# Late adapter gathers issued at once, the down adapter used later, and small adapter rows loaded once

## The edit

GpSimd no longer waits for pieces 7 and 9: all late gathers follow the second one. The split of the down adapter moves behind piece 11 on ScalarE and behind the third product on VectorE, and the two products that use it move behind the first down pair on TensorE. The adapter term of gate/up chunk 1 moves ahead of piece 6's products. The rows of layers 1, 2 and 3 are loaded as 32 rows instead of 96 or 98; VectorE copies them to the other blocks. The bias of layer 3 has a load and a split of its own. The diff, without the host's tables and the smaller waits:

```diff
 GATHERS = ("gu_a", "gu_b", "down_a", "down_b", "l1_a", "l1_b", "l2_a", "l3_a", "l3_b")
 BLOCK = 32
 ROWS, L3_ROWS = 3 * BLOCK, 3 * BLOCK + 2
-ROWS_OF = {"gu_a": P, "gu_b": BLOCK, "down_a": P, "down_b": BLOCK, "l1_a": P, "l1_b": ROWS, "l2_a": P, "l3_a": P,
-           "l3_b": L3_ROWS}
+ROWS_OF = {"gu_a": P, "gu_b": BLOCK, "down_a": P, "down_b": BLOCK, "l1_a": P, "l1_b": BLOCK, "l2_a": P, "l3_a": P,
+           "l3_b": BLOCK}
 G = len(GATHERS)
 GU_A = 2 * KT * RANK
 
...
     down_tail = dram("down_tail", [TAIL, HID])
     l2_w = dram("l2_w", [KT // 2, P, 2 * HID])
     l3_w = dram("l3_w", [KT // 2, P, 2 * HID])
-    l2_b = dram("l2_b", [ROWS, HID])
+    l2_b = dram("l2_b", [BLOCK, HID])
+    l3_bias = dram("l3_bias", [2, HID])
     tables = {
         "gu_a": dram("gu_a", [N_L0 * P, GU_A]),
         "down_a": dram("down_a", [N_L0 * P, DOWN_A_COLS]),
...
 
             for n in range(15):
                 piece(n)
+                if n == 5:
+                    sp.dma_start(l3_b_raw[ROWS:L3_ROWS, :], l3_bias).then_inc(bias_landed, 16)
             sp.dma_start(w_raw[0:TAIL, TAIL_AT:TAIL_AT + HID], down_tail).then_inc(tail_landed, 16)
             piece(15)
             piece(16)
...
             pool.wait_ge(index_ready, 1)
             gather("gu_a", gu_a_raw[:, :])
             gather("gu_b", gu_b_raw[:, :])
-            pool.wait_ge(w_landed[7], 16)
             gather("down_a", down_a_raw[:, :])
             gather("down_b", w_raw[TAIL:P, TAIL_AT:TAIL_AT + HID])
             gather("l1_a", l1_a_raw[:, :])
             gather("l1_b", l1_b_raw[:, :])
-            pool.wait_ge(w_landed[9], 16)
             gather("l2_a", l2_a_raw[:, :])
             gather("l3_a", l3_a_raw[:, :])
-            gather("l3_b", l3_b_raw[:, :])
+            gather("l3_b", l3_b_raw[0:BLOCK, :])
 
         @block.scalar
         def _(act):
...
             unit_hi(8, None)
             act_hi_part(0, CHUNK_TILES[0])
             unit_hi(9, None)
-            a_hi("down_a", down_a_cols, down_a_raw[:, 0:(FT - 1) * RANK], RANK)
             unit_hi(10, None)
             silu(1)
             act_hi_part(1, CHUNK_TILES[1])
+            act.wait_ge(bias_landed, 16)
+            copy(l3_b_rows[ROWS:L3_ROWS, :], l3_b_raw[ROWS:L3_ROWS, :]).then_inc(bias_hi, 1)
             unit_hi(11, None)
+            a_hi("down_a", down_a_cols, down_a_raw[:, 0:(FT - 1) * RANK], RANK)
             silu(2)
             unit_hi(12, None)
             act.wait_ge(act_transposed, CHUNKS)
...
             nc.scalar.activation(act_tail[TAIL:P, :], low("down", slice(0, BLOCK)), ACT.Copy,
                                  scale=L0_SCALE).then_inc(down_t_ready, 1)
             unit_hi(14, None)
-            b_hi_rows(gathered["l1_b"], l1_b_rows[:, :], l1_b_raw[:, :])
+            b_hi_rows(gathered["l1_b"], l1_b_rows[0:BLOCK, :], l1_b_raw[:, :])
             unit_hi(15, 0)
             unit_hi(15, 1)
             a_hi("l2_a", l2_a_cols, l2_a_raw[:, :], RANK2)
...
             def unit_lo(*u):
                 dve.wait_ge(w_hi, UNIT_N[u])
                 lo(split_unit(1, u), raw_unit(u), split_unit(0, u)).then_inc(w_lo, 1)
+
+            def b_copy(landed, dst, raw):
+                dve.wait_ge(landed, 16)
+                nc.vector.tensor_copy(dst, raw).then_inc(b_copied, 1)
 
             def a_copies(table, cols, raw):
                 dve.wait_ge(gathered[table], 16)
...
             unit_lo(8, None)
             act_lo_part(0, CHUNK_TILES[0])
             unit_lo(9, None)
-            a_lo("down", down_a_cols, down_a_raw[:, 0:(FT - 1) * RANK], RANK)
             unit_lo(10, None)
             product(1)
             act_lo_part(1, CHUNK_TILES[1])
             unit_lo(11, None)
             product(2)
+            a_lo("down", down_a_cols, down_a_raw[:, 0:(FT - 1) * RANK], RANK)
+            dve.wait_ge(bias_hi, 1)
+            lo(l3_b_rows[ROWS:ROWS + 1, :], l3_b_raw[ROWS:ROWS + 1, :],
+               l3_b_rows[ROWS:ROWS + 1, :]).then_inc(bias_ready, 1)
             unit_lo(12, None)
             act_lo_part(2, CHUNK_TILES[2][:2])
             unit_lo(13, None)
             a_copies("l1_a", l1_a_cols, l1_a_raw[:, :])
             unit_lo(14, None)
+            b_copy(gathered["l1_b"], l1_b_rows[BLOCK:2 * BLOCK, :], l1_b_raw[:, :])
             dve.wait_ge(b_hi, B_N["l1"])
-            lo(l1_b_rows[2 * BLOCK:ROWS, :], l1_b_raw[0:BLOCK, :], l1_b_rows[0:BLOCK, :]).then_inc(b_ready, 1)
+            lo(l1_b_rows[2 * BLOCK:ROWS, :], l1_b_raw[:, :], l1_b_rows[0:BLOCK, :]).then_inc(b_ready, 1)
             unit_lo(15, 0)
             unit_lo(15, 1)
             a_lo("l2", l2_a_cols, l2_a_raw[:, :], RANK2)
...
             unit_lo(17, 1)
             for h in range(2):
                 x_lo_half(X_N["x1"][h], X1_T[h], 2 * h)
+            for block in (1, 2):
+                b_copy(l2_b_landed, l2_b_rows[block * BLOCK:(block + 1) * BLOCK, :], l2_b_raw[:, :])
             dve.wait_ge(b_hi, B_N["l2"])
-            lo(l2_b_rows[ROWS:P, :], l2_b_raw[0:BLOCK, :], l2_b_rows[0:BLOCK, :]).then_inc(b_ready, 1)
+            lo(l2_b_rows[ROWS:P, :], l2_b_raw[:, :], l2_b_rows[0:BLOCK, :]).then_inc(b_ready, 1)
             dve.wait_ge(t_hi, T_HI_N["l2"] - 1)
             nc.vector.scalar_tensor_tensor(
                 out=t_l2[2 * BLOCK:ROWS, :], in0=low("l2", slice(0, BLOCK)), in1=t_l2[0:BLOCK, :].bitcast(F32),
...
             unit_lo(19, 0)
             x_lo_half(X_N["x2"][1], X3_T[1], 2)
             unit_lo(19, 1)
+            b_copy(gathered["l3_b"], l3_b_rows[BLOCK:2 * BLOCK, :], l3_b_raw[0:BLOCK, :])
             dve.wait_ge(b_hi, B_N["l3"])
-            lo(l3_b_rows[2 * BLOCK:ROWS + 1, :], l3_b_raw[2 * BLOCK:ROWS + 1, :],
-               l3_b_rows[2 * BLOCK:ROWS + 1, :]).then_inc(b_ready, 1)
+            lo(l3_b_rows[2 * BLOCK:ROWS, :], l3_b_raw[0:BLOCK, :], l3_b_rows[0:BLOCK, :]).then_inc(b_ready, 1)
             dve.wait_ge(t_hi, T_HI_N["l3"] - 1)
             lo(t_l3[mid, :], low("l3", slice(0, BLOCK)), t_l3[0:BLOCK, :]).then_inc(t_ready, 1)
             dve.wait_ge(resid_done, RESID_N["l3"])
...
                     at = SPLIT_AT[n] + 2 * i * width
                     for x_part in ((0,) if w_part else (0, 1)):
                         for dst, col in ((gate_bank(c), at), (up_bank(c), at + width)):
-                            mm(dst, x_hl[:, x_part, tile(k)], w_hl[:, w_part, col:col + width],
-                               start=(k == 0 and w_part == 0 and x_part == 0))
-
-            def gate_up_lora(c):
+                            last = mm(dst, x_hl[:, x_part, tile(k)], w_hl[:, w_part, col:col + width],
+                                      start=(k == 0 and w_part == 0 and x_part == 0))
+                return last
+
+            def gate_up_lora(c, last=True):
                 pe.wait_ge(t_ready, T_N["up"])
-                pe.wait_ge(b_copied, c + 1)
+                pe.wait_ge(b_copied, B_COPIED_N[f"gu{c}"])
                 pe.wait_ge(b_ready, B_N[f"gu{c}"])
                 mm(gate_bank(c), t_gu[0][:, :], gu_b_chunk(gu_b_rows, slice(0, ROWS), c))
-                mm(up_bank(c), t_gu[1][:, :], gu_b_chunk(gu_b_rows, slice(0, ROWS), c)).then_inc(gate_up_done, 1)
+                up = mm(up_bank(c), t_gu[1][:, :], gu_b_chunk(gu_b_rows, slice(0, ROWS), c))
+                if last:
+                    up.then_inc(gate_up_done, 1)
 
             def act_transpose(c):
                 pe.wait_ge(product_done, c + 1)
...
             gu_exact(4)
             gu_exact(5)
             gate_up_lora(0)
+            gate_up_lora(1, last=False)
             pe.wait_ge(x_lo, X_N["x"])
             gu_split(6, 0)
             gu_split(6, 1)
...
             act_transpose(0)
             gu_split(7, 1)
             gu_split(8, 0)
-            gu_split(8, 1)
-            gate_up_lora(1)
+            gu_split(8, 1).then_inc(gate_up_done, 1)
             gu_split(9, 0)
             gu_split(9, 1)
-            down_low(0)
             gu_split(10, 0)
             act_transpose(1)
             gu_split(10, 1)
             gate_up_lora(2)
-            down_low(1)
             down_pair(11)
             act_transpose(2)
+            down_low(0)
+            down_low(1)
             down_pair(12)
             down_low(2)
             down_pair(13)
...
             pair(W3[1], 0, (1,), None, (0,))
             pair(W3[1], 0, (0,), None, (1,))
             pe.wait_ge(ones_ready, 1)
+            pe.wait_ge(bias_ready, 1)
+            pe.wait_ge(b_copied, B_COPIED_N["l3"])
             pe.wait_ge(b_ready, B_N["l3"])
             pe.wait_ge(t_hi, T_HI_N["l3"])
             pe.wait_ge(t_ready, T_N["l3"])
```

More of the change, by code:

```diff
@@ L102, in lora_chain_program @@
         "l3_a": dram("l3_a", [N_L3 * P, KT * RANK]),
-        "l3_b": dram("l3_b", [N_L3 * RANK + 1, HID]),
+        "l3_b": dram("l3_b", [N_L3 * RANK, HID]),
     }
@@ L147, in lora_chain_program @@
         gu_b_rows = sb("gu_b_rows", [ROWS, FFN], F32R)
-        l1_b_raw = sb("l1_b_raw", [ROWS, HID])
+        l1_b_raw = sb("l1_b_raw", [BLOCK, HID])
```

(30 more changed lines are left out.)

## The computation

```python
def lora_add(base, inp, A, B):            # L0, F = 1376, rank 16, scale 0.5
    t = einsum('bri,bni->bnr', A[idx], inp)
    return base + einsum('bor,bnr->bno', B[idx], t) * SCALE
gate = lora_add(x @ W_gate.T, x, A_gate, B_gate)
up   = lora_add(x @ W_up.T,   x, A_up,   B_up)
act  = silu(gate) * up
x = x + lora_add(act @ W_down.T, act, A_down, B_down)   # L0
x = x + (x @ B1[idx].T) @ A1[idx].T                     # L1, rank 16
x = x + x @ W2.T + (x @ A2[idx]) @ B2.T * 0.5           # L2, rank 32, B2 shared
x = x + x @ W3.T + bias + (x @ A3[idx].T) @ B3[idx].T   # L3, rank 16
```

## The kernel as it stood

| | |
|---|---|
| time, median of 3 runs | 61.72 us (61.5 to 61.78) |
| profiled execution | 61.09 us, span 59.3 us on its slowest core (58.2 to 59.3) |
| PE matmul | 50.5 us busy, 85% |
| VectorE (DVE) | 33.5 us, 57% |
| ScalarE (ACT) | 29.3 us, 49% |
| GpSimd (POOL) | 11.0 us, 19% |
| DMA | 12.31 MB, mean 208 GB/s over the span |
| granted TensorE clock | 1.000 on core 3, the core shown |

### Its profile

How to read it: one execution, slowest core, us unless ns; L and a number is a source line. 1 busy time by engine, 2 the same in 40 slices (tenths; PEclk the granted TensorE clock), 3 DMA queues, 4 the chain that set the end, 5 groups by cost and what they waited for, 6 DMA issues and landing times.

```text
span 59.3 us, 810 instructions; the slowest of 8 cores (58.2 to 59.3 us)
## 1 busy us (share of the span) xinstructions
PE 50.5 (85%) x299; PEld 39.1 (66%) x299; DVE 33.5 (57%) x57; ACT 29.3 (49%) x55; POOL 11.0 (19%) x15
## 2 busy tenths in 40 slices
PE   1999999999986999953859799999989899899820
PEld 1993852463424788733737799898969799689710
DVE  3020040024999996902772895979963794798610
ACT  2700400006759847008507929699248569945320
POOL 4007500000005888888100000000000000000000
PEclk9999999999999999999999999999999999999999
DMA  0796989999999999999999999995000000000022
GB/s 0 183 344 159 293 265 321 286 264 363 346 347 327 319 352 303 328 336 328 330 277 283 301 278 281 283 379 224 11 0 11 6 0 0 6 0 0 0 75 102
DMA packets 3940, 12.31 MB, mean 208 GB/s; under 512 B 680, under 2 KB 952, under 8 KB 3936
## 3 DMA queue, kind: packets, MB, share of 16 engines
q1 hardware_dynamic: 3392, 11.27, 60.9%
q0 software_dynamic: 400, 0.97, 6.2%
q10 hardware_dynamic: 144, 0.01, 0.2%
HBM read 12.00 MB, written 0.26 MB: 207 GB/s over the span
## 4 chain that ended last, share of the span: by engine, by line
DMA 38%; DVE 19%; PE 18%; ACT 9%; issue 6%; SPq 5%; ACTq 0%
DMA w_raw<-gu 24%; PE banks L552 15%; DMA down_a_raw<-down_a,index 14%; DVE w_hl L431 11%; SPq L271 5%; ACT w_hl L316 4%; DVE l_b_rows L431 2%; PE banks L648 2%; PE banks L606 2%; DVE act_hl L431 1%; DVE act_nat L458 1%; ACT act_hl L316 1%; DVE t_l L431 1%; DVE x_hl L431 1%; ACT x_hl L316 1%
## 5 line engine op out<-in xcount | busy, mean ns | idle before, releaser
L431 DVE TENSOR_TENSOR w_hl<-w_raw,w_hl 128x512 fp32r<-128x512 f32 (+2 forms) x19 | 18.4, 985 | 4.5 <-ACT w_hl L316 3.4
L552 PE MATMUL banks<-w_hl,x_hl 128*128 128x256 f32 (+2 forms) x90 | 17.1, 326 | 1.0 <-ACT w_hl L316 0.7
L316 ACT ACTIVATE w_hl<-w_raw 128x512 fp32r<-128x512 f32 (+2 forms) x19 | 16.0, 858 | 1.2 <-DMA w_raw<-gu 1.1
L552 PEld LDWEIGHTS banks<-w_hl,x_hl 128*128 128x128 f32 x90 | 13.3, 189 | 2.9 <-issue 1.9
L552 PE MATMUL banks<-w_raw 128*128 128x512 f32 x20 | 10.5, 656 | 0.1
L552 PE MATMUL banks<-w_hl,act_hl 128*128 128x256 f32 x60 | 8.6, 293 | 0.0
L552 PE MATMUL banks<-warm 128*128 128x256 f32 x32 | 7.3, 374 | 1.2 <-DVE warm L476 1.2
L552 PEld LDWEIGHTS banks<-w_hl,act_hl 128*128 128x128 f32 x60 | 7.6, 190 | 0.5 <-DVE w_hl L431 0.2
L552 PEld LDWEIGHTS banks<-warm 128*128 128x128 f32 x32 | 5.7, 251 | 2.2 <-DVE warm L476 1.2
L552 PEld LDWEIGHTS banks<-w_raw 128*128 128x128 f32 x20 | 3.5, 202 | 3.6 <-issue 1.9
L290 POOL DMA_INDIRECT down_a_raw<-down_a,index x1 | 1.7, 1691 | 11.5 <-DMA w_raw<-gu 11.5
(11 more groups left out here) (68 smaller groups left out, 53.6 us busy)
## 6 DMA issues: line engine op xcount, KB each, us to landing
w_raw<-gu SPq DMA_DIRECT2D x7, 512.0 KB, 12.7
w_raw<-down_pairs SPq DMA_DIRECT2D x5, 512.0 KB, 17.1
w_raw<-l_w SPq DMA_DIRECT2D x4, 512.0 KB, 16.5
w_raw<-gu SPq DMA_DIRECT2D x2, 704.0 KB, 15.8
w_raw<-piece SPq DMA_DIRECT2D x1, 448.0 KB, 5.4
w_raw<-piece SPq DMA_DIRECT2D x1, 320.0 KB, 3.0
out<-out_nat SPq DMA_DIRECT2D x2, 128.0 KB, 1.8
w_raw<-down_tail SPq DMA_DIRECT2D x1, 192.0 KB, 16.5
```

What stands on the lines that cost most here:

```text
L316: return nc.scalar.activation(dst, src, ACT.Copy)
L431: return nc.vector.tensor_tensor(dst, src, hi.bitcast(F32), ALU.subtract)
L552: return nc.tensor.matmul(dst, stationary, moving, start=start, stop=True, skip_group_check=True)
```

## On the chip

Slower: a run takes 5.5% more time than it did.

The kernel after the change takes 64.73 us (64.27 to 65.36) where the kernel before takes 61.61 us on the same chip: the ratio is 1.055, with a 95% interval of 1.036 to 1.074. That is 3.1 us slower; I had forecast 1.0 us slower and a top of 63.7 us. The profiled execution took 64.63 us, its slowest core (core 6) has a span of 62.8 us.

What follows compares the result with a forecast made beforehand. ScalarE held up by the down adapter in gate/up, later a chain of waits through VectorE: 0.2 us net gain, then copies +0.42, +0.43, +0.42, sum +1.07 us; 62.7 us predicted, range 61.3 to 63.7.

Steps and rivals of the forecast that it cites:

- a gain of 1.5 us at piece 10: Gate/up stage: ScalarE, no longer held up by the down adapter, starts piece 10 near 25.6 instead of 27.15 us.
- a loss of 1.3 in the down stage: Down stage: bias copy, VectorE subtraction and moved down products use up most of the 1.5 us, leaving about 0.2 gained.
- 1.27 for the copies: Small layers: four 32x512 copies on VectorE, 0.42 us each, add 0.42 in layer 1, 0.43 in layer 2, 0.42 in layer 3.
- The delay of the early pieces: Gate/up stage: early gathers, roughly 0.46 MB, pass ahead of the weights, so pieces 7 to 10 come about 1.2 us later at first.
- The bias copy: Down stage: a copy on ScalarE ahead of piece 11, about 0.5 us, as a 32x512 copy takes.
- The moved products: Down stage: down_low(0) and down_low(1), 0.67 and 0.64 us on TensorE, stand between the last transposes and down_pair(12).
- The 0.68 us subtraction on VectorE: Down stage: a subtraction added to VectorE's work, counted among what eats the gain at piece 10.
- The two copies of layer 2: Layer 2: two VectorE copies, 0.84 us, meet 0.41 of slack ahead of the next subtraction of x, adding 0.43.
- The smaller loads buy nothing late: Small layers: loading fewer rows gains no time, because by then the weights are there.

## Afterwards

### Why the direction was right and the size wrong

The main cause of the 3.1 us: the change made the engines' fixed lists behind gate/up chunk 1 2.78 us longer on every core, and it left TensorE waiting 1.46 us before the first pair of down products. With this wait the granted clock halved on three of eight cores, for another 1.53 us on two and 1.15 us on the third. Against that stands an earlier start of this stretch: 0.32 us on the typical core, 0.67 us on the core with the longest span (30.85 us instead of 31.52). Slowest core against slowest core, ScalarE's last copy came 3.62 us later (56.74 to 60.36 us): 0.67 gained, 4.29 lost. The two profiled executions took 61.09 and 64.63 us.

The forecast of about 1 us slower was a gain of 1.5 us at piece 10, a loss of 1.3 in the down stage and 1.27 for the copies. Three steps of it failed: the gain was mis-sized, the loss in the down stage was mis-sized, and the clock stood in the sum with nothing. The direction was right for the reasons given, and not by luck: with TensorE's wait filled, so that the clock stayed up, the kernel was still 3.1% slower.

- **Piece 10 split 1.5 us sooner: wrong by 1.1 us.** The prediction took the 3.52 us wait for the down adapter from core 3, the slowest of eight, where piece 10 was split at 27.15 us, and put it at 25.6 us. Other cores of the kernel before had waited less; the view of waits says, for cores 0 and 2:

```profile
ACT down_a_cols L316 <- DMA down_a_raw<-down_a,index: 0.9, 1, 0.9
...
ACT down_a_cols L316 <- DMA down_a_raw<-down_a,index: 2.1, 1, 2.1
```

  Over eight cores the split of piece 10 moved from a median of 26.45 to 26.08 us: 0.37. From slowest core to slowest it moved by 0.61, from 27.15 to 26.54. So 0.7 us of the miss is the choice of core and 0.5 us is that the piece landed later than forecast: on all eight cores its split now waited for its own landing. The delay of the early pieces was sized rightly (1.2 us forecast, 1.1 measured at piece 6), but the prediction let piece 10 catch up to 0.6 us, and it did not: with the gathers' waits put back, all else as after, this split started near 25.0 us and the stage behind it 1.16 us sooner (medians of the five cores at full clock, on another chip). The Trainium skill, "DMA: Bandwidth & Descriptors", section "Queues, rings and completion order", says that each DMA engine takes turns between the queues that have work, so that early gathers share the engines with the weights. The pieces that land 1.1 us later are in line with this.
- **The down stage: the mechanism right, the term too small.** Forecast was that 1.3 of the 1.5 us gained would be lost there. It lost 1.79 us (from 5.96 to 7.75 us between the chunk 1 copy and the low product, at full clock). The bias copy costs ScalarE 0.78 us ahead of piece 11, not 0.5: 2 rows of 512 take 0.62 us, the copy of 96 rows had taken 0.61. With both bias splits moved into idle time, 0.66 us of it came back. The moved products cost 1.00 us, measured with them moved and the rows loaded as before. The 0.68 us subtraction on VectorE was hidden, and showed only when the products were put back.
- **The copies on VectorE: 1.27 forecast, 0.98 measured.** With rows and bias loaded as before, both stages around them had their old lengths to 0.01 us, and moving the two bias splits alone did not change these lengths, so the 0.98 is the copies'. Layers 1 and 3 came as forecast, 0.44 us each for 0.42: layer 1 with 0.31 up to the down layer's residual and 0.13 behind it, layer 3 between its adapter's first product and the last copy. The two copies of layer 2 were forecast to cost 0.43 us beyond one wait of 0.41 us and cost about 0.1: VectorE had three more waits between them and that one. Timeline of the kernel before, core 3:

```profile
49.01 0.28 DVE L530 SCALAR_TENSOR_TENSOR t_l<-banks,t_l 32x128 fp32r<-32x128 f32 x1 [0.17 <-ACT t_l L406]
49.63 0.23 DVE L431 TENSOR_TENSOR l_a_cols<-l_a_raw,l_a_cols 128x64 fp32r<-128x64 f32 x1 [0.34 <-ACT l_a_cols L316]
50.15 1.29 DVE L431 TENSOR_TENSOR w_hl<-w_raw,w_hl 128x512 fp32r<-128x512 f32 x2 [0.30 <-ACT w_hl L316]
```

  After the change these three waits are gone and the one of 0.41 us stands at 0.43. Both copies are on the chain that ended last all the same: a place on the chain after the change does not say what an operation added.
- **The smaller loads buy nothing late: right, but not the whole.** Once the gathers are early, the fewer bytes do count: on one chip piece 6 starts at 18.3 and 18.4 us in the two kernels that have them, and at 19.1 and 19.4 us in the two with early gathers and the rows loaded three times.
- **The clock: left out.** The prediction asked what each engine would have to do, not what TensorE's new wait would do to TensorE. In the kernel before, the waits in this stage were 0.71 us ahead of the transposes and 0.54 us ahead of the second low products, the first down pair followed these without a wait, and the clock stayed at 1.00. Timeline and window of the kernel before, core 3:

```profile
30.83 0.66 PE L606 MATMUL banks<-identity,act_nat 128*128 128x128 f32 x4 [0.71 <-DVE act_nat L458]
...
33.47 1.66 PE L552 MATMUL banks<-w_hl,act_hl 128*128 128x256 f32 x12
...
34.00:37.00 3.00, 3.00 (x29) 2.95 (x27) 2.32 (x4) 1.86 (x4) 0.00 (x0) 1.00 1.04 279
```

  With the products moved away and the bias copy put in, TensorE waited 1.46 us ahead of that pair; 0.65 of this is the bias copy, as 0.81 were left when the copy was moved. Eight matmuls on zeros in that wait took no work away, left the stages at full clock as they were (27.98 us), and the kernel went from 5.5% to 3.1% over the one before. Shortening the wait to 0.81 us by moving the bias copy (2.7% over), or filling it with the old products (1.8% over), also left no core at the halved clock in this stage. The Trainium skill, "TensorE: Matmul & The Clock Gate", section "A second HAM failure mode: psum-queue depth-cycling", tells of another kernel in which TensorE idled briefly between groups of matmuls so often that its clock went back and forth between its two levels. The trace agrees in part: short waits were enough here too, but there were few, the longest of 1.46 us, and the clock fell once in this stage. Why some cores fall and others with the same waits don't is open.

The intervals of the kernel after and of the one with the wait filled overlap from 1.036 to 1.043; the counts of cores with a mean granted clock under 0.98 (9 of 32 against 1 of 40) and the unchanged stage lengths carry this reading more than the times do.

### What to carry to other kernels

A wait taken out of a fixed list is worth what the cores wait, less what the early transfers take from the weights in flight: read it on all cores and not only on the slowest, as another core can be the slowest afterwards. Ask of every moved operation where its engine stood idle: the bias copy cost 0.66 us more in one place than a few instructions earlier, and the products moved out of a wait cost 1.00 us in a busy stage and left idle time behind where they had stood. On a kernel timed by its slowest of eight cores, a clock that halves on only some cores costs the whole kernel, so look at the granted clock of every core whenever a change makes a wait of TensorE longer.

### What the runs showed of the hardware

- A copy's time went with its columns, not its rows: 2x512 took 0.62 us on ScalarE, 96x512 0.61; on VectorE a subtraction of 1x512 took 0.69 us, of 32x512 0.68.
- Behind the same wait of 1.45 us the granted clock halved on some cores and stayed at 1.00 on others, in both kernels that had it: three of eight in each profiled execution. On one core it fell some 0.1 us before the wait was over, on the others 1.4 to 1.8 us after it. In the six other kernels that were profiled, the one before among them, the wait was 0.81 us or less and no core showed it in that stage. One or two cores showed it between 20 and 26 us instead in three of the five kernels with early gathers and a shorter wait before the down pair (with the gathers early alone, 0.55 on core 1 from 23 to 26 us).
- At the halved clock sixteen small matmuls (128*32, 128x128) took 2.06 us instead of 1.20, and the stretch around them 1.5 us more on five cores of two kernels; on a sixth the clock was back as they began, and the stretch took 1.15 us more.
